# A bias row moved from a GpSimd pass into the accumulation of TensorE

**Trace summary.** How to read it: one execution, slowest core, us unless ns; L and a number is a source line. 1 busy time by engine, 2 the same in 40 slices (tenths; PEclk the granted TensorE clock), 3 DMA queues, 4 the chain that set the end, 5 groups by cost and what they waited for, 6 DMA issues and landing times.

```text
span 3184.3 us, 68143 instructions
## 1 busy us (share of the span) xinstructions
PE 2968.3 (93%) x27392; PEld 2264.6 (71%) x27392; DVE 2483.9 (78%) x5398; ACT 1642.2 (52%) x3413; POOL 674.3 (21%) x654
## 2 busy tenths in 40 slices
PE   4699999999999999999999999999999999999874
PEld 3467777777777777777777777777777777777653
DVE  5478788778878877887887887887788788778753
ACT  4345555555456555545655555555555565555432
POOL 1122122212212221212222121222122122212110
PEclk7799999999999999999999999999999999999976
DMA  7111111111111111111111111111111111111100
GB/s 198 27 36 41 41 45 37 48 44 38 44 41 42 39 44 49 36 46 41 40 41 44 46 36 49 37 37 47 44 40 42 41 43 37 44 49 37 37 16 27
DMA packets 244154, 141.05 MB, mean 44 GB/s; under 512 B 29312, under 2 KB 243840, under 8 KB 243840
## 3 DMA queue, kind: packets, MB, share of 16 engines
q1 hardware_dynamic: 243840, 136.70, 16.6%
HBM read 48.50 MB, written 12.58 MB: 19 GB/s over the span
## 4 chain that ended last, share of the span: by engine, by line
PE 75%; DVE 15%; ACT 5%; issue 3%; DVEq 1%; SPq 1%; POOL 0%; DMA 0%; POOLq 0%; ACTq 0%
PE ps L549 55%; PE ps L677 5%; PE ps L726 4%; PE ps L580 4%; PE ps L718 2%; DVE pt_lo L1150 2%; PE ps L666 1%; ACT h_s L827 1%; DVE L_h_l L1015 1%; DVE L_h_l L980 1%; DVE L_h_l L1000 1%; DVE L_h_l L1042 1%; DVEq L910 1%; DVE L_ht_lo L945 1%; DVE L_ht_lo L952 1%
## 5 line engine op out<-in xcount | busy, mean ns | idle before, releaser
L862 ACT ACTIVATE sc<-sc,L_neg_max 128x128 f32<-128x128 f32 x1536 | 471.9, 391 | 389.6 <-DVE L_neg_max L1129 385.3
L549 PE MATMUL ps<-w_hi,L_ht_hi 128*128 128x384 f16 x1536 | 503.6, 328 | 3.5 <-DVE pt_lo L1150 3.2
L549 PE MATMUL ps<-w_lo,L_ht_hi 128*128 128x384 f16 x1536 | 503.0, 327 | 0.0
L549 PE MATMUL ps<-w_hi,L_ht_lo 128*128 128x384 f16 x1536 | 502.8, 327 | 0.0
L1266 POOL TENSOR_TENSOR L_small<-L_small,neg_half 128x2 f32<-128x2 f32 x192 | 143.8, 749 | 1666.8 <-DVE L_small L1197 859.7
L549 PE MATMUL ps<-L_ht_hi,w_hi 128*128 128x256 f16 x1152 | 317.7, 276 | 13.8 <-issue 6.9
L549 PE MATMUL ps<-a_ht_hi,w_hi 128*128 128x256 f16 x1152 | 317.5, 276 | 4.7 <-DVE a_ht_lo L945 4.7
L549 PE MATMUL ps<-L_ht_lo,w_hi 128*128 128x256 f16 x1152 | 317.6, 276 | 0.0
L549 PE MATMUL ps<-L_ht_hi,w_lo 128*128 128x256 f16 x1152 | 317.5, 276 | 0.0
L549 PE MATMUL ps<-a_ht_lo,w_hi 128*128 128x256 f16 x1152 | 317.3, 275 | 0.0
L549 PE MATMUL ps<-a_ht_hi,w_lo 128*128 128x256 f16 x1152 | 317.2, 275 | 0.0
(11 more groups left out here) (146 smaller groups left out, 7689.4 us busy)
## 6 DMA issues: line engine op xcount, KB each, us to landing
stack_q<-qk_hi SPq DMA_DIRECT2D x512, 48.0 KB, 1.9
stack_k<-qk_hi SPq DMA_DIRECT2D x512, 48.0 KB, 1.9
adj<-adj SPq DMA_DIRECT2D x128, 128.0 KB, 2.6
x<-x SPq DMA_DIRECT2D x32, 384.0 KB, 3.1
stack_q<-qk_lo SPq DMA_DIRECT2D x256, 48.0 KB, 1.9
stack_k<-qk_lo SPq DMA_DIRECT2D x256, 48.0 KB, 2.0
out<-x SPq DMA_DIRECT2D x32, 384.0 KB, 2.8
adjt<-adj_t SPq DMA_DIRECT2D x32, 128.0 KB, 2.3
```

The source lines that it names most:

```text
L549: mm = pe.matmul(tile, a(k), b(k), start=(k == 0 and n == 0), stop=(k == C - 1 and n == 2))
L862: e = act.activation(sc[:, b % 2, h, :], sc[:, b % 2, h, :], ACT.Exp, bias=neg_max[kind][:, b, h:h + 1])
```

**Old kernel.**

| what | value |
|---|---|
| median of three runs | 3186.08 us (3185.93 to 3187.14) |
| the profiled execution | 3186.09 us, span 3184.3 us |
| PE busy | 2968.3 us, 93% |
| DVE busy | 2483.9 us, 78% |
| ACT busy | 1642.2 us, 52% |
| POOL busy | 674.3 us, 21% |
| chain of waits by engine | PE 75%, DVE 15%, ACT 5%, issue 3% |

**Computes.**

```python
u = einsum('bid,bjd->bij', h, h) / temper
delta = softmax(u) * adjacency_matrix
attn = delta / (sum(delta, -1) + 1e-10)
hl = h @ wl.T + b_l
hs = h @ ws.T + b_s
hr = h @ wr.T + b_r          # the term of the change
ctx = (attn * upper) @ hl + diag(attn)[..., None] * hs + (attn * lower) @ hr
h = relu(layer_norm(ctx) * g + beta)
```

**Change tried.** The bias row, scaled by 64 as the weights are, is split once into a high and a low float16 row on two partitions per bias (`bias_rows`, 128x384, zero elsewhere). For each graph of an hr projection a matmul of `bias_ones` (ones on those two partitions, zero on the other 126) with `bias_rows` opens the accumulation, ahead of the nine products. GpSimd's pass and its signal are gone; C0 and C1 wait for ScalarE's copy-out of hr instead. Two rows fewer are broadcast to 128 partitions; two small loads, some memsets at the start and one ScalarE and three VectorE instructions during the weight split are new.

```diff
-            def row_projection(tile, weight, ht, full, turn):
+            def row_projection(tile, weight, ht, full, turn, bias=None):
                 w = WEIGHTS.index(weight)
                 if not turn.from_on(1):
                     pe.wait_ge(weight_split, w + 1)
+                    if bias is not None:
+                        pe.wait_ge(bias_ready, 1)
                 for g in range(2):
+                    if bias is not None:
+                        pe.matmul(tile[:, g * 512:g * 512 + D], bias_ones[:, BIASES.index(bias), :], bias_rows[:, :],
+                                  start=True, stop=False)
                     nodes = slice(g * P, (g + 1) * P)
                     split_products(tile[:, g * 512:g * 512 + D],
                                    [lambda k, h=h: h[:, k, nodes] for h in ht],
-                                   [lambda k, m=m: m[:, w, k, :] for m in (w_hi, w_lo)], full if g else None)
+                                   [lambda k, m=m: m[:, w, k, :] for m in (w_hi, w_lo)], full if g else None,
+                                   opens=bias is None)
...
-                    tile_free(kind, job, turn, "X" + l, "hl" + l)
+                    tile_free(kind, job, turn, "X" + l, "hl" + l, "hr" + l)
...
-                    pe.wait_ge(g_biased.sem, g_biased.at(kind, "hr" + l, turn))
...
+                    if n + 4 == len(WEIGHTS):
+                        act.wait_ge(bias_loaded, 16 * len(BIASES))
+                        act.activation(bias_hi, bias_f32, ACT.Copy, scale=WSCALE).then_inc(bias_split, 1)
...
             dve.memset(G["L0"]["h_l"][:, :, :], 1.0).then_inc(ones_ready, 1)
+            dve.memset(bias_f32, 0.0)
+            dve.memset(first_rows[:, 0:1], 0.0)
+            dve.memset(first_rows[:, 1:2], 1.0)
+            dve.memset(bias_ones[:, :, :], 0.0)
+            dve.drain()
...
+                        dve.wait_ge(bias_split, 1)
+                        dve.scalar_tensor_tensor(bias_f32, bias_f32, WSCALE, bias_hi, ALU.mult, ALU.subtract)\
+                           .then_inc(bias_split, 1)
+                        dve.wait_ge(bias_split, 2)
+                        dve.tensor_scalar(bias_f32, bias_f32, first_rows[:, 1:2], None, ALU.mult).then_inc(bias_split, 1)
+                        dve.wait_ge(bias_split, 3)
+                        dve.scalar_tensor_tensor(bias_rows[:, :], bias_hi, first_rows[:, 0:1], bias_f32, ALU.mult,
+                                                 ALU.add).then_inc(bias_ready, 1)
...
-                elif part == "bias":
-                    pool.wait_ge(ps.reader(kind, job), ps.read_by["S"].at(kind, job, turn))
-                    pool.tensor_tensor(h_r[:, :, :], h_r[:, :, :], both_graphs(rows[f"L2_br{l}"]), ALU.add)\
-                        .then_inc(g_biased.sem, 1)
```

More of the change, by code:

```diff
@@ L52 @@
 FIRST_WEIGHT = {"mL0": 0, "mR0": 1, "H0": 2, "mL1": 3, "mR1": 4, "H1": 5}
+BIASES = ("L2_br0", "L2_br1")
 L0_ROWS = ("L0_b0", "L0_b1", "L0_a", "L0_c")
@@ L106 @@
     --L2:hl0 -L0:C1.root ---L3:X1.hi -L0:C1.apply -L0:F.res ---L3:X1.lo --L2:hr0.out ---L3:X0 --L2:hs0 -L0:F.stats
-    --L2:S0.delta --L2:hr0.bias ---L3:S2.add ---L3:S3 -L0:F.root --L2:hl0.out -L0:F.shift ---L3:X0.hi ---L3:X0.lo
+    --L2:S0.delta ---L3:S2.add ---L3:S3 -L0:F.root --L2:hl0.out -L0:F.shift ---L3:X0.hi ---L3:X0.lo
     --L2:X0 -L0:F.norm ---L3:P0 --L2:hs0.out -L1:I --L2:X0.mask ---L3:S2.max ---L3:S3.add -L1:I.hi -L1:I.lo
@@ L113 @@
     L0:I.hi -L1:K.stack_hi L0:I.lo -L1:Q.stack_lo --L2:hr1 -L1:K.stack_lo --L2:hl1 ---L3:T.hi ---L3:T.lo
-    --L2:hl1.out --L2:X1 --L2:hr1.out ---L3:Y --L2:hr1.bias ---L3:Y.res --L2:hs1 --L2:X1.mask ---L3:Y.stats
+    --L2:hl1.out --L2:X1 --L2:hr1.out ---L3:Y ---L3:Y.res --L2:hs1 --L2:X1.mask ---L3:Y.stats
     --L2:hs1.out ---L3:Y.root -L1:S1 -L1:S1.add -L1:S1.max ---L3:Y.shift --L2:C1 -L1:S0 L0:mL0 --L2:C1.ctx
@@ L239, in graph_stack_kernel @@
         rows = {n: sb(f"row_{n}", [P, D]) for n in (
-            "L0_b0", "L0_b1", "L0_a", "L0_c", "L1_bv", "L1_bo", "L2_bl0", "L2_bs0", "L2_br0",
-            "L2_bl1", "L2_bs1", "L2_br1", "L2_a", "L2_c", "L3_bv", "L3_bo")}
+            "L0_b0", "L0_b1", "L0_a", "L0_c", "L1_bv", "L1_bo", "L2_bl0", "L2_bs0",
+            "L2_bl1", "L2_bs1", "L2_a", "L2_c", "L3_bv", "L3_bo")}
+        bias_rows = sb("bias_rows", [P, D], F16)
+        bias_ones = sb("bias_ones", [P, 2, P], F16)
+        first_rows = sb("first_rows", [P, 2])
         cols = {n: sb(f"col_{n}", [P, C]) for n in ("L0_a", "L0_c", "L2_a", "L2_c")}
@@ L284, in graph_stack_kernel @@
         h_s = sb("h_s", [P, 2, D])
+        bias_f32 = h_r[:, 0, :]
+        bias_hi = h_s[:, 0, :].bitcast(F16)[:, 0:D]
         G["L0"]["t32"] = m_all[:, 0:2, :].rearrange("p s f -> p (s f)").bitcast(F32).rearrange("p (c t) -> p c t", c=C)
@@ L342, in graph_stack_kernel @@
         vector_link = sem("vector_link")
+        bias_cleared = sem("bias_cleared")
+        bias_loaded = sem("bias_loaded")
+        bias_split = sem("bias_split")
+        bias_ready = sem("bias_ready")
         ps = Tiles(sem("ps_full"), {"V": sem("ps_read_vector"), "S": sem("ps_read_scalar")}, psum)
@@ L373, in graph_stack_kernel @@
         g_negmax = signal("g_negmax", {"L2": {"0": "S0.max", "1": "S1.max"}})
-        g_biased = signal("g_biased", {"L2": parts("bias", "hr0", "hr1")})
         g_var = of_each(g_kinds, "var", {"C0": "C0.stats", "C1": "C1.stats", "F": "F.stats"})
@@ L478, in do @@
                         load_params(L0_ROWS, L0_COLS, l0_params_loaded)
+                    if n == 3:
+                        sp.wait_ge(bias_cleared, len(BIASES))
+                        for q, name in enumerate(BIASES):
+                            sp.dma_start(bias_f32[32 * q:32 * q + 2, :],
+                                         vectors[name].unsqueeze(0).to_broadcast([2, D])).then_inc(bias_loaded, 16)
                     if n + 4 == len(WEIGHTS):
@@ L543, in _, with split_products @@
         def _(pe):
-            def split_products(tile, stationary, moving, last):
+            def split_products(tile, stationary, moving, last, opens=True):
                 (a_hi_, a_lo_), (b_hi_, b_lo_) = stationary, moving
@@ L548, in split_products @@
                     for n, (a, b) in enumerate(((a_hi_, b_hi_), (a_hi_, b_lo_), (a_lo_, b_hi_))):
-                        mm = pe.matmul(tile, a(k), b(k), start=(k == 0 and n == 0), stop=(k == C - 1 and n == 2))
+                        mm = pe.matmul(tile, a(k), b(k), start=(opens and k == 0 and n == 0),
+                                       stop=(k == C - 1 and n == 2))
                 if last is not None:
@@ L695, in do @@
                 elif base in ("hl", "hr", "hs"):
-                    row_projection(tile, f"L2_{base[1]}{l}", g_ht, full, turn)
+                    row_projection(tile, f"L2_{base[1]}{l}", g_ht, full, turn,
+                                   f"L2_br{l}" if base == "hr" else None)
                 elif job == "T0":
@@ L901, in _ @@
             dve.memset(G["L0"]["h_l"][:, :, :], 1.0).then_inc(ones_ready, 1)
+            dve.memset(bias_f32, 0.0)
[3 more added lines that the diff above has]
+            dve.drain()
+            for q in range(len(BIASES)):
+                dve.memset(first_rows[32 * q:32 * q + 1, 0:1], 1.0)
+                dve.memset(first_rows[32 * q:32 * q + 1, 1:2], 0.0)
+                dve.memset(bias_ones[32 * q:32 * q + 2, q, :], 1.0).then_inc(bias_cleared, 1)
+            dve.drain()
             dve.memset(v_hi[:, :, :, :], 1.0).then_inc(ones_ready, 1)
```

**Predicted.** TensorE, busy 93% of the span, was taken to bound the steady part. hr1's matmuls 10.4 us, hr0's hidden, the removed pass about nothing and the start 1 to 2 us gave about +12 us, 3198 us, range 3190 to 3210.

**After the run.** The edit hardly moved the run time (+0.22%).

| | before | after |
|---|---|---|
| median | 3187.14 us (3184.26 to 3190.07, 11 runs) | 3193.76 us (3192.13 to 3195.56, 11 runs) |
| profiled execution (span) | 3186.09 us (3184.3) | 3195.43 us (3193.7) |
| PE busy | 2968.3 us | 2991.1 us |
| POOL busy | 674.3 us | 542.7 us |

The ratio is 1.0022, 95% interval [1.0013, 1.0031]: 6.6 us slower by the medians, 4 to 10 us by the interval. The two profiled executions lie 9.3 us apart, as before's lies 1.05 us under its median and after's 1.67 us above its own; the trace is read for places, the medians for sizes.

What follows compares the result with a forecast made beforehand.

Steps and rivals of the forecast that it cites:

- the start: Ahead of the turns: memsets, two loads and four short weight-split instructions, less two broadcasts, add an estimated 1 to 2 us.
- hr1's bias matmuls: Behind hr1 TensorE's chain runs without a break, so 0.33 us is paid each turn, 10.4 us over 32.
- hr0's matmuls: Behind hr0, TensorE idles 0.97 us at X0 for VectorE's subtraction, so 0.33 us more should vanish in that wait.
- Ones on two partitions: On TensorE, two partitions save nothing: the array gets 128 rows, mostly zeros; each 384-column matmul costs about 0.163 us.
- What is removed is worth about nothing: GpSimd's pass, 2.35 us in the turn shown, delays neither TensorE nor VectorE, so dropping it gains about nothing.
- The strongest way to the other side: Pass delays GpSimd's small roots, so VectorE before X0: half a microsecond each turn, about 3180 us (faster by over 0.2%: 0.04).

**Why the time rose, and by less than forecast.**

The forecast was 3198 us, 12 us more, within 3190 to 3210; measured were 3193.76 us, 6.6 us more. The direction and the place were right, and two terms were mis-sized: the pass that goes was put at nothing and was worth 3 to 5 us, and the start probably cost more than its 1 to 2 us. The two errors partly cancel. The range held because it reached 8 us below the forecast, a margin for which no term of the prediction stood.

In what follows hr0 and hr1 are the two projections of a turn (one of 32, each a pair of graphs) that get this bias, X0 and X1 TensorE's transposes that come behind them, and the pass is GpSimd's addition of the bias row, which the change takes away.

- **Main cause, as forecast: hr1's bias matmuls lie on the path.** TensorE works without a break behind hr1, so two matmuls of 0.163 us each lengthen every turn: from X0 to X1 it is 23.37 us against 23.04, which is the forecast's 10.4 us over 32 turns. With the bias matmuls of hr1 alone the kernel took 3192.24 us, with those of hr0 alone 3183.34 us: 8.9 us between them. Most of what is missing to 10.4 stands in the last two turns of the two traces, where TensorE's granted clock differed (0.93 and 1.00 in the last but one).
- **hr0's matmuls are free, as forecast.** They end ahead of a wait of TensorE for VectorE, which shrank from 0.97 to 0.64 us a turn, from 29.4 to 20.4 us in all. With hr0's alone, X0 to X1 took 23.05 us and X1 to X0 70.32, as before.
- **Ones on two partitions cost a whole matmul, as forecast:** 0.16 us from start to start, like the products with 128 full rows.
- **"What is removed is worth about nothing": the step that failed.** It was read from one turn in which VectorE's residual addition had started first and kept its 0.96 us, and from there being no row in which TensorE waits for GpSimd. In two turns of the same trace GpSimd's pass had started 0.08 us ahead, the addition took 2.55 us, and the turn was 1.95 us longer, 1.59 us more than the same hesitation of VectorE costs without the pass. TensorE's rows do show it, under VectorE's name: two waits for VectorE's subtraction behind the addition, 3.2 us together, are in the profile before and not after. With the pass dropped alone the kernel took 3180.47 us against 3185.51, 5.0 us less; with the pass kept but held until the addition was done, 3181.54 against 3185.32, 3.8 us less. So the kernel before paid 3 to 5 us for the pass, by its meetings with VectorE's work. What lies between 3.2 and 5.0 us is not placed.
- **The start, 1 to 2 us in the forecast, is not settled.** Between the pass dropped alone and hr0's matmuls alone lie 2.9 us, and all 11 runs of the one are below all 11 of the other, so something of the change costs that much although hr0's matmuls are hidden. How much of it is the start is open: the first X0 stood between 174.72 and 176.90 us in the traces, at 176.12 and 176.38 us in two without any of the new start. Some of it comes later. In the four traces with bias matmuls five or six stretches from X1 to X0 are 0.2 to 0.9 us over the usual 70.32 us, in each of three without them only two are (by 0.36 us, and by 1.95 in the kernel before). Why is not shown.
- **The strongest way to the other side** was a gain through GpSimd's small roots. The pass did cost VectorE time, but by holding up its residual addition, not by delaying a root, and the gain was smaller than hr1's price. By the forecast's own sum, half a microsecond in each of 32 turns would have given 3182 us, not 3180.

The sum, corrected, is 10.4 us for hr1's matmuls less 3.8 to 5.0 for the pass, 5.4 to 6.6 us, and up to 2.9 us with the start and hr0. That is 5.4 to 9.5 us; 6.6 were measured, with an interval of 4 to 10. The parts need not add one by one, though: in the changed kernel with the pass put back beside the matmuls, the ratio to before was 1.0025, no more than the 1.0022 without it. There the pass began 0.33 us later, behind the addition in all steady turns, which is enough to keep it out of the addition's way.

The Trainium skill, SBUF — State Buffer, section "Who interferes with whom", says that a VectorE instruction with two SBUF inputs contends with a GpSimd instruction that reads SBUF, that whoever issues first has the ports for the whole instruction, and that the other fully blocks. The traces agree nearly: the addition reads two tensors in SBUF, and either it or the pass was longer (2.55 for 0.96 us, or 2.35 for 1.80), by the order of their starts. It was longer by 1.59 us where 1.73 us of the pass were left, and the pass by 0.55 us where 0.67 us of the addition were left. VectorE's subtraction, which reads one of its inputs from PSUM, kept its 0.95 us beside the pass.

**What to carry to other kernels.**

Ask of each added matmul which wait ends next behind it: the same 0.33 us was free ahead of a wait for VectorE and paid in full where TensorE led. A GpSimd pass that overlaps VectorE's two-input work in SBUF should be judged from the longest of that work's durations, not from one turn or the median, and a row in which TensorE waits for VectorE can have its cause on GpSimd. A near tie between the two was lost in two of 32 turns here, and one wait on the right signal settled it without moving the work to another engine.

**What the hardware showed that was not expected.**

A delay of 0.36 us on VectorE became 1.95 us of turn, only because it changed which of two engines started first (0.29 us in VectorE's favour in a normal turn, 0.08 us in GpSimd's in the long one). The delay is not a random one: in the kernel before, with the pass dropped and with the pass held back it came in the same two turns (at 1846.30 and 2032.84 us, 1847.66 and 2032.63, 1848.22 and 2033.16). Each time a packet on the queue of instructions began about 0.7 us later; this is the one in the long turn's window from 1846.5 to 1847.5 us:

```profile
q14 instruction: 1, 0.01, 3.1%
```

So the delay may belong to the loading of VectorE's code; that was not tested.

The kernel before ranged over 7.5 us in 32 runs (3182.74 to 3190.22), with the pass dropped over 3.1 us and with the pass held back over 3.6 us in 11 runs each. Whether the number of lost ties differs from run to run was not shown, since only one run of before has a trace; a fall of the granted clock, 1.7 us in some traces and absent in others, is another source of such a spread.
